# Loading q and k of the next heads in parts, in the non-causal attention layers of a macaron stack

## The chip, the cores and the metric

One core of one Trainium2 chip runs the whole program. The metric is the device time of one execution in microseconds: the median of three runs, beside one further execution that the hardware profiler recorded. All rows come from that execution.

## The reference

Input is a sequence of 2048 tokens with 128 channels. Six layers follow one another, each behind a layer norm and with a residual: a non-causal attention with routed values and outputs, a causal attention, the first layer again, a small feed-forward net, a windowed attention, the feed-forward net again. The change is in the non-causal attention alone, which runs twice, with 16 heads of 64 channels:

```python
q = jnp.einsum('btc,hdc->bhtd', x, Wq)
k = jnp.einsum('btc,hdc->bhtd', x, Wk)
...
scores = jnp.einsum('bhid,bhjd->bhij', q * scale, k)
probs = jax.nn.softmax(scores, axis=-1)
attn = jnp.einsum('bhij,bhjd->bihd', probs, v)
```

So each head has a score matrix of 2048 by 2048, a softmax over its rows, and a product with 2048 values.

## The kernel before, in words

`switch_attention` (line 584) is called twice. A prelude computes q and k of all heads and stores them in DRAM (`qk_dram`) as pairs of fp16 halves, a high and a low part. Then the heads run one after another, through a loop over 32 **steps** each (`steps`, line 586): a step is one chunk c of 512 queries (four chunks, eight steps each) and two tiles of 128 keys. The scores are made with keys on the partitions and queries in the columns, and the kernel keeps two heads in SBUF (`slot` is the head's number modulo 2): `k_a` holds the high half of k twice, `q_a` both halves of q, `q_b` the high half of q and one further row, `k_b` the low half of k (lines 118 and 119).

The further row of `q_b` holds the rows' maxima, which are found ahead of the scores: for a head n + 1, while head n runs, TensorE makes 64 **pieces** (line 734), each 128 queries by 512 keys, ScalarE copies each to SBUF (line 853), VectorE folds them to maxima (lines 948 to 957), and four small transfers per chunk write them into the row (`load_row`, line 649). Piece p goes into step 2 + 30p/64, so pieces 0, 1 and 2 belong to step 2, pieces 3 and 4 to step 3, and piece 48 to step 24 (`at_step`, line 595). Pieces go through two PSUM banks (`work`), so piece p waits until piece p - 2 has been copied.

A step of TensorE (line 813) issues, in this order: the first half of the scores of the step three ahead (lines 755 and 756, in the last three steps those of the next head), a third of the step's pieces, the second half of those scores, the values matmuls of this step's first key tile (lines 773 and 775, sixteen), further pieces, the values of the second key tile, the last pieces. The scores need the exponential of the step before the last to have emptied their bank; the values need VectorE's low part of the probabilities (line 962).

ScalarE's step: at step 0 the copy of the last output of the head before (line 866), at step 2 the high part of that output (line 872), which waits for VectorE to normalise it (line 973, done in VectorE's step 0); then the exponential of the step two ahead (line 859), then the copies of the pieces. VectorE's step: the low part of the step two ahead (line 962), outputs, then the folding of a group of eight pieces.

SP (line 623) issues all these transfers, in one order written out by hand; an instruction that waits holds up all behind it. For head n (line 682): wait until all scores of head n - 1 are issued and done, and load q and k of head n + 1 with six transfers of 256 KB (`load_qk`, line 639: k_a twice, q_a twice, q_b, k_b); maxima of chunk 3 of head n; values of head n + 1 (line 657); fourth output of head n - 1; for heads 1 to 3 and the last a mask; then for chunks 0 to 2 the maxima of head n + 1 and the output of head n (`turn_output`, line 664: wait for the output's low part, line 977, store it to DRAM, wait for the store, read it back in another layout). The third output of head n thus stands in the queue directly in front of the loads for head n + 2.

Each of the six loads adds 16 to a semaphore, the first four to `a_loaded`, the last two to `b_loaded`. TensorE waits for `a_loaded` at piece 0 (line 737) and for `b_loaded` at the first scores of the head (line 748).

Of the kernel before, what the change touches and what calls it, by code (L numbers as in the profile page):

```python
# [20 lines left out]
P = 128  # L21
T, C = 2048, 128
NT = T // P
H, D, E = 16, 64, 8
QC = 512
NCH = T // QC
QB = QC // P
# [27 lines left out]
def build(nc, a, out):  # L55

    ctx = ExitStack()
    with ctx:
# [46 lines left out]
        def scratch(name, shape):  # L105
            return nc.dram_tensor(name, shape, F16, kind="Internal").ap()
# [6 lines left out]
        qk_dram = scratch("qk_dram", (2, 2, H * D, T))  # L113
# [5 lines left out]
        q_a, k_a, q_b, k_b = (halves[:, i] for i in range(4))  # L119
# [27 lines left out]
        sem = {n: ctx.enter_context(nc.semaphore(n)) for n in SIGNALS}  # L147
        past = dict.fromkeys(SIGNALS, 0)
# [435 lines left out]
        def switch_attention():  # L584

            steps = [(c, kt) for c in range(NCH) for kt in range(0, NT, 2)]
            ST = len(steps)
            last_of = {c: max(i for i, s in enumerate(steps) if s[0] == c) for c in range(NCH)}
# [31 lines left out]
            with nc.Block() as block:  # L620

                @block.sync
                def _(sp):
                    v_loaded = (sem["v_loaded0"], sem["v_loaded1"])
                    a_loaded = (sem["a_loaded0"], sem["a_loaded1"])
                    b_loaded = (sem["b_loaded0"], sem["b_loaded1"])
                    o_stored = (sem["o_stored0"], sem["o_stored1"])
                    o_read = (sem["o_read0"], sem["o_read1"], sem["o_read2"], sem["o_read3"])
                    row = (sem["row0"], sem["row1"], sem["row2"], sem["row3"])
                    qk_stored = (sem["qk_stored0"], sem["qk_stored1"], sem["qk_stored2"], sem["qk_stored3"])  # L630

                    def store_qk(j):
                        for w in range(2):
                            g = 2 * j + w
                            sp.wait_ge(sem["qk_lo"], past["qk_lo"] + NCH * (g + 1))
                            for part in range(2):
                                sp.dma_start(qk_dram[w, part, j * P:(j + 1) * P, :], stage[g % 4][part]).then_inc(qk_stored[g % 4], 16)

                    def load_qk(n):
                        s = n % 2  # L640
                        rows = slice(n * D, (n + 1) * D)
                        sp.dma_start(k_a[0:D, s, :], qk_dram[1, 0, rows, :]).then_inc(a_loaded[s], 16)
                        sp.dma_start(k_a[D:P, s, :], qk_dram[1, 0, rows, :]).then_inc(a_loaded[s], 16)
                        sp.dma_start(q_a[0:D, s, :], qk_dram[0, 0, rows, :]).then_inc(a_loaded[s], 16)
                        sp.dma_start(q_a[D:P, s, :], qk_dram[0, 1, rows, :]).then_inc(a_loaded[s], 16)
                        sp.dma_start(q_b[0:D, s, :], qk_dram[0, 0, rows, :]).then_inc(b_loaded[s], 16)
                        sp.dma_start(k_b[0:D, s, :], qk_dram[1, 1, rows, :]).then_inc(b_loaded[s], 16)

                    def load_row(n, c):
                        sp.wait_ge(sem["mx_ready"], past["mx_ready"] + n * NCH + c + 1)  # L650
                        for b in range(QB):
                            t = QB * c + b
                            sp.dma_start(q_b[D:D + 1, n % 2, t * P:(t + 1) * P], mx16[:, t:t + 1],
                                         allow_slow_non_contiguous=True).then_inc(row[c], 16)

                    def load_values(n):
                        sp.dma_start(vpack[:, n % 2, :, 0:2 * D], v_dram[:, n, :].rearrange("(n p) c -> p n c", p=P)).then_inc(v_loaded[n % 2], 16)

                    def load_mask(c, dst, signal):
                        src = mask_dram[c * QC:(c + 1) * QC].rearrange("(g t) h e -> t h g e", t=GT)  # L660
                        for k in range(GT):
                            sp.dma_start(dst[k::GT, :, k * E:(k + 1) * E], src[k]).then_inc(signal, 16)

                    def turn_output(n, c):
                        sp.wait_ge(sem["o_split"], past["o_split"] + n * NCH + c + 1)
                        sp.dma_start(o_dram[n, c * QC:(c + 1) * QC, :].rearrange("(t p) d -> p t d", p=P),
                                     o_hl[:, c % 2]).then_inc(o_stored[c % 2], 16)
                        sp.wait_ge(o_stored[c % 2], past[f"o_stored{c % 2}"] + 16 * (2 * n + c // 2 + 1))
                        sp.dma_start(o_rows[n * GT:(n + 1) * GT, c * NG8 // 4:(c + 1) * NG8 // 4, :],
                                     o_dram[n, c * QC:(c + 1) * QC, :].rearrange("(g t) d -> t g d", t=GT)).then_inc(o_read[c], 16)  # L670

                    moves(sp, store_qk, load_qk)
                    for s in range(2):
                        sp.wait_ge(sem[f"v_stored{s}"], past[f"v_stored{s}"] + 16 * UNITS // 2)
                    load_values(0)
                    load_values(1)
                    for s in range(4):
                        sp.wait_ge(qk_stored[s], past[f"qk_stored{s}"] + 32 * 4)
                    load_qk(1)
                    for c in range(NCH - 1):  # L680
                        load_row(0, c)
                    for n in range(H):
                        if 1 <= n < H - 1:
                            sp.wait_ge(sem["scores_ready"], past["scores_ready"] + n * ST)
                            load_qk(n + 1)
                        load_row(n, NCH - 1)
                        if 1 <= n < H - 1:
                            sp.wait_ge(sem["pv_done"], past["pv_done"] + PV_CREDIT + n * ST)
                            load_values(n + 1)
                        if n > 0:  # L690
                            turn_output(n - 1, NCH - 1)
                        if 1 <= n <= 3:
                            if n == 1:
                                sp.wait_ge(sem["mask_zero"], past["mask_zero"] + 1)
                            load_mask(n - 1, bd_mask[:, (n - 1) * NG8 // 4:n * NG8 // 4, :], sem["mask_loaded"])
                        if n == H - 1:
                            sp.wait_ge(sem["mask_zero"], past["mask_zero"] + 2)
                            load_mask(3, bd_mask3, sem["mask3_loaded"])
                        for c in range(NCH - 1):
                            if n + 1 < H:  # L700
                                load_row(n + 1, c)
                            turn_output(n, c)
                    turn_output(H - 1, NCH - 1)

# [19 lines left out]
                def _(pe):  # L724
# [9 lines left out]
                    def piece(n, slot, p):  # L734
                        i, kc = p // NCH, p % NCH
                        if p == 0:
                            pe.wait_ge(sem[f"a_loaded{slot}"], past[f"a_loaded{slot}"] + 32 * n + (32 if slot else 64))
                        if not (first(n) and p < 2):
                            pe.wait_ge(sem["work_copied"], past["work_copied"] + n * NP + p - 1)
                        pe.matmul(work[p % 2], q_a[:, slot, i * P:(i + 1) * P], k_a[:, slot, kc * QC:(kc + 1) * QC],  # L740
                                  start=True, stop=True).then_inc(sem["work_ready"], 1)

                    def scores(n, slot, i, kk):

                        c, kt = steps[i]
                        kt += kk
                        if kk == 0 and i == 0:
                            pe.wait_ge(sem[f"b_loaded{slot}"], past[f"b_loaded{slot}"] + 16 * n + (16 if slot else 32))
                        if kk == 0 and (i == 0 or steps[i - 1][0] != c):
                            pe.wait_ge(sem[f"row{c}"], past[f"row{c}"] + n * 16 * QB + 16 * QB)  # L750
                        if kk == 0 and not (first(n) and i < 2):
# [291 lines left out]
            for s in range(2):  # L1043
                for name, total in (("pv_stored", 32 * UNITS // 2), ("mix_stored", 64), ("pv_loaded", 16 * UNITS // 2),
                                    ("bd_loaded", 16 * GT * UNITS // 2), ("v_stored", 16 * UNITS // 2), ("v_loaded", 16 * H // 2),
                                    ("a_loaded", 64 * H // 2), ("b_loaded", 32 * H // 2), ("o_stored", 16 * 2 * H)):
                    past[f"{name}{s}"] += total
            for s in range(4):
                past[f"qk_stored{s}"] += 32 * 4
# [851 lines left out]
```

## Time and profile before

| | us |
|---|---|
| median of 3 runs | 4473.5 (4471.22 to 4478.32) |
| the profiled execution | 4471.1 |
| its span, first to last instruction | 4469.4 |
| first and last start of a scores matmul (line 755), both layers | 302.5 and 4158.3 |

Busy shares over the whole span: TensorE's matmuls 86%, VectorE 79%, ScalarE 71%, GpSimd 2%; the mean granted clock of TensorE is 0.935 of full speed. These are means over six layers. How to read the rows: times are microseconds from the span's start; a row of a time line is start, duration, engine, line of the kernel, operation, and in square brackets how long the engine was idle in front of it and what ended that. PE is TensorE, ACT ScalarE, DVE VectorE, SPq the queue of SP's transfers. Durations of neighbours on an engine overlap a little, as each instruction starts before the end of the one ahead of it is drawn; matmuls above all.

### The profile page before, as it was taken

The numbers are of one execution on the slowest core, as the hardware profiler recorded it, in microseconds if no ns is written. First come the engines' busy times: TensorE is split into PE (matmuls) and PEld (weight loads), VectorE is DVE, ScalarE is ACT, GpSimd is POOL, SyncE is SP. The second block draws the span as 40 slices with busy tenths as digits, with TensorE's granted clock in tenths as the row PEclk, the third lists the DMA queues.
The fourth block names the chain that finished last, engine by engine and source line by source line (L and its number), as shares of the span: only waits on it lengthen the run. The fifth ranks groups of instructions, "written<-read, shape, count | busy, mean of one in ns | idle before, by whom it ended". The sixth has DMA issues, their size and how long they took to land. (4 is left out here: it accounts for less than half of the span.)

```text
span 4469.4 us, 83785 instructions
## 1 busy us (share of the span) xinstructions
PE 3863.8 (86%) x34059; PEld 2505.0 (56%) x34059; DVE 3520.7 (79%) x4934; ACT 3187.7 (71%) x5230; POOL 69.3 (2%) x47
## 2 busy tenths in 40 slices
PE   3579899999998979999999974699899899999777
PEld 1236566665665656566666662256566565666665
DVE  6668889888988848888888837588888888898565
ACT  2368788887888648888888842588788788887322
POOL 0000000000000000000000000000000000000011
PEclk8779999999999979999999997799999999999888
DMA  4943432324233100000000017723432423323200
GB/s 115 226 128 35 52 36 38 47 34 52 33 41 44 22 20 1 1 1 1 1 1 1 1 57 191 190 31 36 49 37 32 53 33 47 39 32 37 57 1 10
DMA packets 558591, 208.38 MB, mean 47 GB/s; under 512 B 491888, under 2 KB 527856, under 8 KB 558208
## 3 DMA queue, kind: packets, MB, share of 16 engines
q1 hardware_dynamic: 558208, 203.02, 26.9%
q8 instruction: 271, 4.44, 0.4%
q14 instruction: 112, 0.92, 0.1%
HBM read 114.72 MB, written 88.08 MB: 45 GB/s over the span
## 5 line engine op out<-in xcount | busy, mean ns | idle before, releaser
L962 DVE TENSOR_TENSOR prob<-prob 128x1024 f16<-128x1024 f32 x1024 | 1346.2, 1363 | 273.4 <-ACT prob L859 271.0
L853 ACT ACTIVATE fold<-psum 128x512 f16<-128x512 f32 x2048 | 1205.9, 609 | 313.2 <-PE psum L740 286.1
L773 PE MATMUL psum<-vpack,prob 128*128 128x129 f16 x8192 | 1158.3, 223 | 35.1 <-DVE prob L962 32.3
L775 PE MATMUL psum<-vpack,prob 128*128 128x129 f16 x8192 | 1154.1, 222 | 0.0
L859 ACT ACTIVATE prob<-psum 128x1024 f32<-128x1024 f32 x1024 | 1050.2, 1031 | 24.1 <-PE psum L756 24.1
L740 PE MATMUL psum<-qkv 128*128 128x512 f16 x2048 | 816.8, 403 | 168.1 <-DMA qkv<-qk_dram 138.1
L775 PEld LDWEIGHTS psum<-vpack,prob 128*128 128x128 f16 x8192 | 813.3, 99 | 217.4 <-issue 16.6
L773 PEld LDWEIGHTS psum<-vpack,prob 128*128 128x128 bf16 x8192 | 809.0, 99 | 217.6 <-DVE prob L962 94.9
L756 PE MATMUL psum<-qkv 65*128 65x512 f16 x2048 | 792.0, 387 | 0.0
L755 PE MATMUL psum<-qkv 128*128 128x512 f16 x2048 | 788.7, 385 | 2.9 <-ACT prob L859 2.9
L948 DVE TENSOR_TENSOR fold<-fold 128x2048 f16<-128x2048 f16 (+2 forms) x768 | 598.9, 780 | 70.4 <-ACT fold L853 52.9
L1361 DVE TENSOR_TENSOR prob<-prob 128x1024 f16<-128x1024 f32 (+2 forms) x448 | 373.3, 878 | 45.7 <-ACT prob L1271 24.9
L740 PEld LDWEIGHTS psum<-qkv 128*128 128x128 f16 x2048 | 205.5, 100 | 355.2 <-DMA qkv<-qk_dram 151.9
L1255 ACT ACTIVATE fold<-psum 128x512 f16<-128x512 f32 (+1 forms) x640 | 335.8, 564 | 38.8 <-PE psum L1164 17.1
L1204 PE MATMUL psum<-vpack,prob 128*128 128x129 f16 x2176 | 308.4, 220 | 7.8 <-ACT o_sb L1283 4.2
L1206 PE MATMUL psum<-vpack,prob 128*128 128x129 f16 x2176 | 307.3, 220 | 0.0
L756 PEld LDWEIGHTS psum<-qkv 65*128 65x128 f16 x2048 | 201.4, 98 | 147.3 <-issue 16.0
L755 PEld LDWEIGHTS psum<-qkv 128*128 128x128 f16 x2048 | 202.9, 99 | 119.9 <-issue 6.5
L1160 PE MATMUL psum<-qkv 128*128 128x512 f16 (+1 forms) x640 | 233.6, 371 | 20.8 <-ACT fold L1255 8.9
L1204 PEld LDWEIGHTS psum<-vpack,prob 128*128 128x128 bf16 x2176 | 212.1, 98 | 60.4 <-ACT o_sb L1283 25.9
L1206 PEld LDWEIGHTS psum<-vpack,prob 128*128 128x128 f16 x2176 | 212.8, 98 | 46.7 <-issue 9.9
L1184 PE MATMUL psum<-qkv 65*128 65x512 f16 (+3 forms) x640 | 223.8, 351 | 0.0
(216 smaller groups left out, 4307.7 us busy)
## 6 DMA issues: line engine op xcount, KB each, us to landing
qkv<-qk_dram SPq DMA_DIRECT2D x192, 256.0 KB, 7.0
pv_dram<-arena SPq DMA_DIRECT2D x32, 512.0 KB, 4.3
qk_dram<-fold SPq DMA_DIRECT2D x32, 512.0 KB, 5.2
v_dram<-arena SPq DMA_DIRECT2D x16, 1024.0 KB, 6.6
vpack<-v_dram SPq DMA_DIRECT2D x32, 512.0 KB, 10.4
o_dram<-o_now SPq DMA_DIRECT2D x128, 128.0 KB, 2.1
arena<-o_dram SPq DMA_DIRECT2D x128, 128.0 KB
qk_dram<-qkv SPq DMA_DIRECT2D x16, 512.0 KB, 4.4
```

The source lines that it names most:

```text
L740: pe.matmul(work[p % 2], q_a[:, slot, i * P:(i + 1) * P], k_a[:, slot, kc * QC:(kc + 1) * QC], start=True, stop=True).then_inc(sem["work_r ...
L755: pe.matmul(dst, k_a[:, slot, kt * P:(kt + 1) * P], q_a[:, slot, q], start=True, stop=False)
L756: mm = pe.matmul(dst, k_b[0:D + 1, slot, kt * P:(kt + 1) * P], q_b[0:D + 1, slot, q], start=False, stop=True)
L773: pe.matmul(o_ps[:, b, 0:2 * D + 1], p_hi(i)[:, cols], v, start=kt == 0 and b % 2 == 0, stop=False, skip_group_check=True)
L775: mm = pe.matmul(o_ps[:, b, 0:2 * D + 1], p_lo(i)[:, cols], v, start=False, stop=kt == NT - 1, skip_group_check=True)
L853: act.activation(fold[:, gr % 2, i % 2, kc * QC:(kc + 1) * QC], work[p % 2], ACT.Copy, scale=1.0 / MAX_UNIT).then_inc(sem["work_copied"], 1)
L859: act.activation(prob[:, i % PB, :], sc[i % 2].rearrange("p a b -> p (a b)"), ACT.Exp, scale=SCORE_SCALE).then_inc(sem["exp_done"], 1)
L948: dve.tensor_tensor(buf[:, :, 0:half], buf[:, :, 0:half], buf[:, :, half:2 * half], ALU.max).then_inc(sem["folded"], 1)
L962: dve.tensor_tensor(p_lo(i), prob[:, i % PB, :], p_hi(i), ALU.subtract).then_inc(sem["lo_done"], 1)
L1204: pe.matmul(o_ps[:, b, 0:2 * D + 1], p_hi(i)[:, cols], v, start=kt == 0 and b % 2 == 0, stop=False, skip_group_check=True)
L1206: mm = pe.matmul(o_ps[:, b, 0:2 * D + 1], p_lo(i)[:, cols], v, start=False, stop=end, skip_group_check=True)
L1361: ins = dve.tensor_tensor(p_lo(i)[:, lo:up], prob[:, i % PB, lo:up], p_hi(i)[:, lo:up], ALU.subtract)
```

## The change: what it does

`load_qk` is split. `load_k` has the three transfers of k. `load_q` loads a range of q's chunks of 512 columns with three transfers; inside the loop it takes one chunk at a time, 64 KB a transfer. In the body of head n, q of head n + 2 is loaded by chunk c = 0, 1, 2, each as soon as head n's own scores of that chunk are done, in front of the maxima of that chunk. k and q's last chunk of head n + 2 follow behind the maxima of chunk 2 and a wait for the last scores of head n, in front of the third output's store. They were behind it. The load at the loop's top is gone. Heads 0 and 1 still load whole, now q first.

The semaphores: `a_loaded` counts k_a and q_a's first three chunks, and is waited for at piece 0 as before; `b_loaded` counts k_b, q_b and all of the last chunk, and its wait moves from the first scores to piece 48, the first that reads the last chunk. For heads 0 and 1 the counts are as they were.

```diff
--- before.py
+++ after.py
@@ -636,15 +636,22 @@
                             for part in range(2):
                                 sp.dma_start(qk_dram[w, part, j * P:(j + 1) * P, :], stage[g % 4][part]).then_inc(qk_stored[g % 4], 16)
 
-                    def load_qk(n):
-                        s = n % 2
-                        rows = slice(n * D, (n + 1) * D)
+                    def load_k(n):
+                        s, rows = n % 2, slice(n * D, (n + 1) * D)
                         sp.dma_start(k_a[0:D, s, :], qk_dram[1, 0, rows, :]).then_inc(a_loaded[s], 16)
                         sp.dma_start(k_a[D:P, s, :], qk_dram[1, 0, rows, :]).then_inc(a_loaded[s], 16)
-                        sp.dma_start(q_a[0:D, s, :], qk_dram[0, 0, rows, :]).then_inc(a_loaded[s], 16)
-                        sp.dma_start(q_a[D:P, s, :], qk_dram[0, 1, rows, :]).then_inc(a_loaded[s], 16)
-                        sp.dma_start(q_b[0:D, s, :], qk_dram[0, 0, rows, :]).then_inc(b_loaded[s], 16)
                         sp.dma_start(k_b[0:D, s, :], qk_dram[1, 1, rows, :]).then_inc(b_loaded[s], 16)
+
+                    def load_q(n, c0, c1):
+                        s, rows, cols = n % 2, slice(n * D, (n + 1) * D), slice(c0 * QC, c1 * QC)
+                        loaded = b_loaded[s] if c0 == NCH - 1 else a_loaded[s]
+                        sp.dma_start(q_a[0:D, s, cols], qk_dram[0, 0, rows, cols]).then_inc(loaded, 16)
+                        sp.dma_start(q_a[D:P, s, cols], qk_dram[0, 1, rows, cols]).then_inc(loaded, 16)
+                        sp.dma_start(q_b[0:D, s, cols], qk_dram[0, 0, rows, cols]).then_inc(b_loaded[s], 16)
+
+                    def load_qk(n):
+                        load_q(n, 0, NCH)
+                        load_k(n)
 
                     def load_row(n, c):
                         sp.wait_ge(sem["mx_ready"], past["mx_ready"] + n * NCH + c + 1)
@@ -680,9 +687,6 @@
                     for c in range(NCH - 1):
                         load_row(0, c)
                     for n in range(H):
-                        if 1 <= n < H - 1:
-                            sp.wait_ge(sem["scores_ready"], past["scores_ready"] + n * ST)
-                            load_qk(n + 1)
                         load_row(n, NCH - 1)
                         if 1 <= n < H - 1:
                             sp.wait_ge(sem["pv_done"], past["pv_done"] + PV_CREDIT + n * ST)
@@ -697,8 +701,15 @@
                             sp.wait_ge(sem["mask_zero"], past["mask_zero"] + 2)
                             load_mask(3, bd_mask3, sem["mask3_loaded"])
                         for c in range(NCH - 1):
+                            if n + 2 < H:
+                                sp.wait_ge(sem["scores_ready"], past["scores_ready"] + n * ST + last_of[c] + 1)
+                                load_q(n + 2, c, c + 1)
                             if n + 1 < H:
                                 load_row(n + 1, c)
+                            if n + 2 < H and c == NCH - 2:
+                                sp.wait_ge(sem["scores_ready"], past["scores_ready"] + (n + 1) * ST)
+                                load_k(n + 2)
+                                load_q(n + 2, NCH - 1, NCH)
                             turn_output(n, c)
                     turn_output(H - 1, NCH - 1)
 
@@ -734,7 +745,9 @@
                     def piece(n, slot, p):
                         i, kc = p // NCH, p % NCH
                         if p == 0:
-                            pe.wait_ge(sem[f"a_loaded{slot}"], past[f"a_loaded{slot}"] + 32 * n + (32 if slot else 64))
+                            pe.wait_ge(sem[f"a_loaded{slot}"], past[f"a_loaded{slot}"] + 64 + 128 * (n // 2))
+                        if i == NT - QB and kc == 0:
+                            pe.wait_ge(sem[f"b_loaded{slot}"], past[f"b_loaded{slot}"] + 32 + 112 * (n // 2))
                         if not (first(n) and p < 2):
                             pe.wait_ge(sem["work_copied"], past["work_copied"] + n * NP + p - 1)
                         pe.matmul(work[p % 2], q_a[:, slot, i * P:(i + 1) * P], k_a[:, slot, kc * QC:(kc + 1) * QC],
@@ -744,8 +757,6 @@
 
                         c, kt = steps[i]
                         kt += kk
-                        if kk == 0 and i == 0:
-                            pe.wait_ge(sem[f"b_loaded{slot}"], past[f"b_loaded{slot}"] + 16 * n + (16 if slot else 32))
                         if kk == 0 and (i == 0 or steps[i - 1][0] != c):
                             pe.wait_ge(sem[f"row{c}"], past[f"row{c}"] + n * 16 * QB + 16 * QB)
                         if kk == 0 and not (first(n) and i < 2):
@@ -1043,7 +1054,7 @@
             for s in range(2):
                 for name, total in (("pv_stored", 32 * UNITS // 2), ("mix_stored", 64), ("pv_loaded", 16 * UNITS // 2),
                                     ("bd_loaded", 16 * GT * UNITS // 2), ("v_stored", 16 * UNITS // 2), ("v_loaded", 16 * H // 2),
-                                    ("a_loaded", 64 * H // 2), ("b_loaded", 32 * H // 2), ("o_stored", 16 * 2 * H)):
+                                    ("a_loaded", 64 + 128 * (H // 2 - 1)), ("b_loaded", 32 + 112 * (H // 2 - 1)), ("o_stored", 16 * 2 * H)):
                     past[f"{name}{s}"] += total
             for s in range(4):
                 past[f"qk_stored{s}"] += 32 * 4
```

## Rows read from the trace of the kernel before

**Rows 1.** Table of waits: engine, line, what for: us in total, times, longest us.

```profile
PE psum L740 <- DMA qkv<-qk_dram: 138.1, 28, 7.0
```

**Rows 2.** Time line of TensorE, one boundary: start us, us, engine line, [idle before].

```profile
692.61 0.38 PE L756 MATMUL psum<-qkv 65*128 65x512 f16 x1
...
704.56 0.38 PE L756 MATMUL psum<-qkv 65*128 65x512 f16 x1
...
708.77 0.58 PE L740 MATMUL psum<-qkv 128*128 128x512 f16 x1 [3.83 <-DMA qkv<-qk_dram]
...
712.43 0.38 PE L755 MATMUL psum<-qkv 128*128 128x512 f16 x1
```

**Rows 3.** Time line of ScalarE, the same boundary.

```profile
706.77 0.42 ACT L872 ACTIVATE o_now<-o_now 128x256 f16<-128x256 f32 x1 [3.38 <-DVE o_now L973]
707.10 1.00 ACT L859 ACTIVATE prob<-psum 128x1024 f32<-128x1024 f32 x1
709.40 0.60 ACT L853 ACTIVATE fold<-psum 128x512 f16<-128x512 f32 x1 [1.29 <-PE psum L740]
```

**Rows 4.** Time line of VectorE, the same boundary.

```profile
704.60 1.29 DVE L962 TENSOR_TENSOR prob<-prob 128x1024 f16<-128x1024 f32 x1
...
714.17 1.39 DVE L962 TENSOR_TENSOR prob<-prob 128x1024 f16<-128x1024 f32 x1 [4.71 <-ACT prob L859]
```

**Rows 5.** Time line of ScalarE, high part of the last output, six heads.

```profile
386.09 0.42 ACT L872 ACTIVATE o_now<-o_now 128x256 f16<-128x256 f32 x1 [3.38 <-DVE o_now L973]
...
785.02 0.42 ACT L872 ACTIVATE o_now<-o_now 128x256 f16<-128x256 f32 x1 [3.36 <-DVE o_now L973]
...
1023.84 0.42 ACT L872 ACTIVATE o_now<-o_now 128x256 f16<-128x256 f32 x1 [3.38 <-DVE o_now L973]
...
1502.02 0.42 ACT L872 ACTIVATE o_now<-o_now 128x256 f16<-128x256 f32 x1 [3.43 <-DVE o_now L973]
...
2991.04 0.42 ACT L872 ACTIVATE o_now<-o_now 128x256 f16<-128x256 f32 x1 [3.39 <-DVE o_now L973]
...
4110.34 0.42 ACT L872 ACTIVATE o_now<-o_now 128x256 f16<-128x256 f32 x1 [3.75 <-DVE o_now L973]
```

**Rows 6.** Time line of TensorE, the same wait three heads later.

```profile
947.30 0.61 PE L740 MATMUL psum<-qkv 128*128 128x512 f16 x1 [6.69 <-DMA qkv<-qk_dram]
```

**Rows 7.** Time line of SP's queue (DMA issues), the boundary of rows 2.

```profile
689.32 2.41 SPq L653 DMA_DIRECT2D qkv<-mx  x4
697.65 0.37 SPq L666 DMA_DIRECT2D o_dram<-o_now  x1
...
699.96 0.50 SPq L642 DMA_DIRECT2D qkv<-qk_dram  x1
```

**Rows 8.** Lines 643 and 647: issues (ns min/median/max) and time to landing.

```profile
L643 SPq DMA_DIRECT2D qkv<-qk_dram x32: 596/597/976, 109.7 to 4025.0; - x32
...
DMA to landing us min/median/max: 4.2/6.1/7.2
...
L647 SPq DMA_DIRECT2D qkv<-qk_dram x32: 590/597/602, 112.2 to 4027.7; - x32
...
DMA to landing us min/median/max: 6.2/12.3/13.5
```

**Rows 9.** Time line of TensorE, steps 2 to 4 of the last head, both layers.

```profile
1501.19 0.23 PE L773 MATMUL psum<-vpack,prob 128*128 128x129 f16 x1 [0.62 <-DVE prob L962]
...
1503.40 0.39 PE L755 MATMUL psum<-qkv 128*128 128x512 f16 x1 [1.13 <-ACT prob L859]
...
1505.19 0.38 PE L755 MATMUL psum<-qkv 128*128 128x512 f16 x1
...
4109.51 0.23 PE L773 MATMUL psum<-vpack,prob 128*128 128x129 f16 x1 [0.93 <-DVE prob L962]
...
4111.72 0.44 PE L755 MATMUL psum<-qkv 128*128 128x512 f16 x1 [1.13 <-ACT prob L859]
...
4114.97 0.57 PE L755 MATMUL psum<-qkv 128*128 128x512 f16 x1
```

## Prediction

> **What bounds the kernel now.** I read the table of waits first, then the time lines of the four engines around one change of head, then the same place in other heads. The table names one wait on a load: TensorE in front of L740, the first of the 64 "max" matmuls (pieces) of the next head, 28 times, 138.1 us, 4.93 us each [rows 1]. Fourteen heads of two layers make 28: those whose q and k are loaded inside the loop.
>
> The boundary that I work through is at 700 to 714 us. The last scores matmul of the old head starts at 692.61 and is done by 693.0; TensorE comes to the first piece in step 2 of the new body, after the scores matmul of 704.56, so at 704.78, and gets it at 708.77, 3.83 us idle; step 3 begins at 712.43 [rows 2]. The matmuls behind the wait are slow: 0.58 us at 708.77, where the same shape takes 0.38 at 712.43, so the granted clock is at its lower level (1.2 of 2.4 GHz) for a part of step 2.
>
> Beside it a second chain runs, which no load can shorten. ScalarE stands until 706.77 for VectorE's normalised output (call this moment E), makes its high part, then the exponential of 707.10 (1.00 us), then the copy of a piece (0.60 us) [rows 3]. VectorE delivers the low part for step 2 (704.60 plus 1.29 us: 705.9) just before E, and is then idle 4.71 us until 714.17 [rows 4]. VectorE is thus no bound here; it waits for what waits for the load.
>
> Is a microsecond of earlier landing a microsecond of time? From the piece's start to the next E it is 785.02 - 708.77 = 76.25 us after a stall of 3.83, and 1023.84 - 947.30 = 76.54 after one of 6.69 [rows 2, 5, 6]. The rest of the head does not absorb the stall; it passes on whole.
>
> **Why the load is late.** SP works its queue in order. The row loads of chunk 2 go at 689.32 (2.4 us, so SP is free by 691.8), then SP stands for the third output, stores it at 697.65, waits for that store, reads it back, and only at 699.96 issues the six loads of the head after [rows 7]. The scores that free the buffers were done at 693.0: 7 us are lost to the order alone, and two q transfers stand in front of the semaphore's full count.
>
> **The change, part by part.**
>
> The loads of k move in front of the store. Their wait is met at 693.0, SP is free, so the first goes at 693.0 and the second about 0.6 us later (that is what an issue takes), 693.6. The second load of today's six lands a median of 6.1 us, at most 7.2 us, after its issue [rows 8], which gives 699.7 to 700.8, against 704.78 where it is wanted. Upper bound from the slowest of the six, whose median is 12.3 and maximum 13.5 us: 705.9 to 707.1 [rows 8]. Even 705.9 costs nothing, for the values of step 2 wait until 705.9 anyway. I take 6.1, as the same transfer in the same place of the order. Stall removed: all 28.
>
> q's first three chunks are 64 KB transfers behind scores of the running head, up to a head's length before they are wanted; three chunks times three issues, at 0.6 us at most, lie in stretches in which SP waits for row maxima. Price 0; the cover would have to shrink by tens of microseconds to show. The last chunk of q and k's second half now have a wait of their own, at piece 48 (step 24) instead of at the scores; 22 steps behind the first piece. Price 0. The waits on TensorE are as many as before. For heads 0 and 1 the order inside the group of six changes, in the prelude and in a head that is no part of the 28. Price 0.
>
> What stands behind the new waits: the third output's store. Six issues of 0.6 us from 693.0 end at 696.6, before the 697.65 at which its data are ready, so the issue is not late; its landing may be, behind 960 KB. All that follows it on SP (row loads of chunk 3, values) is wanted in the second half of the next head. Price 0, upper bound among the rivals.
>
> **What is late next.** With the piece at 704.78, TensorE does it and the second half of the scores (some 0.6 us, to 705.4), waits for the low part (705.9), does values, piece 1 and values to 707.0 or 707.2 (0.9 us of values is half a step without pieces [rows 9]), and then needs a work bank for piece 2, which the copy of piece 0 frees: E + 0.33 (high part, 706.77 to 707.10) + 1.0 (exponential) + 0.6 (copy) by the durations drawn, a little less as neighbours overlap, and 0.2 for the piece. So step 3 begins at E + 2.1. From step 3 to the next E it is 785.02 - 712.43 = 72.6 us [rows 2, 5]. A head then takes 74.7 us. Those are some 31 steps, 2.3 us each; ScalarE's exponential and two copies (1.0 + 2 x 0.6 = 2.2 us at most) keep pace, and VectorE meets step 3 with the same work done as now, so I keep the 72.6.
>
> **The sum.** From E of the first boundary to E behind the last, 14 heads take 1115.9 us in the first layer and 1119.3 in the second [rows 5]: 79.83 a head. Gain before the clock: 28 x (79.83 - 74.7) = 143.6 us.
>
> Against it stands the clock. Behind the change TensorE still idles in that stretch, from 705.4 to 705.9 and from 707.2 to 708.6. The trace has the same chain without a load twice, at the step into each layer's last head [rows 9]: idle 0.62 and 1.13 in the first layer, and the step that follows takes 1505.19 - 1503.40 = 1.79 us; idle 0.93 and 1.13 in the second, and there the matmul of 4111.72 is slow (0.44) and the step takes 3.25. A fall costs 1.5 us, and it came once in two. My idle sum, 0.5 + 1.4 = 1.9, lies between theirs, 1.75 and 2.06. The price is bounded by none (0) and all 28 (42 us); I take a quarter, 7 falls, 10 us, since a single idle time of that size did nothing in the first of them. The Trainium skill's page "TensorE: Matmul & The Clock Gate" says in "A second HAM failure mode: psum-queue depth-cycling" that brief idles between groups of matmuls which cycle through PSUM banks make the clock swing, as piece 2's wait would; by that the gain would be 102 us. Its section "HAM oscillation" ties the fall to waits for transfers; by that it would be 144. The rows hold one case of each.
>
> 143.6 - 10 = 133 us. The profiled execution took 4471.1 us (1.7 around its span), so it would become 4338; it lies 2.4 us under the median of the runs shown, 4473.5, which gives **4340 us**.
>
> **The rivals.**
>
> A, the clock falls at each boundary: for it the second layer's case, against it the first's. 143.6 - 42 = 102 us: 4372. Chance 0.12.
>
> B, SP comes to k no earlier, because something in front (the row maxima of chunk 2, the earlier store) holds it until 700: only the shorter group counts, k lands 6.1 us after 700.5, at 706.6 in place of 708.77: 2.2 x 28 = 60 us, 4413. Against it, 691.8 [rows 7]. At its worst nothing changes. Chance 0.05.
>
> C, VectorE becomes the bound: with its 4.71 us gone, a lag at the head's end could push E later. Half of 143.6 would be left: 4402. Against it: at step 3 it stands as now, and 76.25 beside 76.54. Chance 0.05.
>
> D, slower: the store of the third output lands so late behind 960 KB that SP gives the row loads of chunk 3 too late for the scores of step 21, 18 x 2.3 us behind 712.43, at 754. Today SP is through with the group in front of them at 703.6 (six issues from 699.96). It decides from a delay of about 40 us, each further microsecond costs 28, and the gain of 5.1 a head has to be eaten first; at 47 us it would be 4473.5 + 28 x (7 - 5.1) = 4527. Against it: the whole group of six lands within 17 us. Chance 0.03.
>
> **How the numbers follow.** The forecast has 0.75; its own range is 4326 (no fall, step 3 at E + 2.0) to 4352 (half fall). The range runs from 4325 to 4390: it takes in A, and leaves out B, C and D, 0.13. A measurement tells about 0.2%, 9 us, from no change. Faster 0.96 (forecast, A, C and most of B), same 0.01 (the end of B), slower 0.03 (D).
>
> **What would show it.** Right: no wait of L740 on a load; k's issue some 7 us ahead of the third output's store; the high part of the last output still waited for by 3.4 us; step 3 at 2.1 us behind E; 74 to 76 us from E to E; a fall of the clock at few boundaries. Wrong: a wait of L740 or L755 on another load, an E to E of over 77 us with the clock up, or a slower head elsewhere than at the boundary.

## The result, and the profile after

The changed kernel takes 4339.5 us, the median of four runs (4338.1 to 4341.9), against 4472.4 for the kernel before, measured beside it. The ratio is 0.970, 95% interval 0.969 to 0.972. The profiled execution's span is 4340.2 us against 4469.4.

The lines have moved: pieces are now L753, scores L766 and L767, values L784, copies of pieces L864, the high part of an output L883, VectorE's low part L973 (in the kernel before, L973 was the normalised output, which is now L984). In SP's queue L641 and L642 are the two loads of `k_a`, L660 the row loads, L673 an output's store and L676 its read-back. First the table of waits, with the columns of [rows 1]; behind it the same two rows of the kernel before.

```profile
ACT o_now L883 <- DVE o_now L984: 113.3, 38, 3.7
...
PE psum L753 <- ACT fold L864: 65.3, 90, 7.8
```

```profile
ACT o_now L872 <- DVE o_now L973: 112.1, 38, 3.7
PE psum L740 <- ACT fold L853: 27.2, 62, 8.3
```

The wait of a piece on a load is gone altogether. What is left in front of L753 are waits for copies: 65.3 us in 90 places, where the kernel before had 27.2 us in 62, so 28 more, as many as there are boundaries. ScalarE still waits for the normalised output, 113.3 us against 112.1.

SP's queue at a boundary, to be held against [rows 7]:

```profile
669.74 2.44 SPq L660 DMA_DIRECT2D qkv<-mx  x4
673.45 0.49 SPq L641 DMA_DIRECT2D qkv<-qk_dram  x1
673.99 1.33 SPq L642 DMA_DIRECT2D qkv<-qk_dram  x1
...
678.12 0.40 SPq L673 DMA_DIRECT2D o_dram<-o_now  x1
680.95 0.29 SPq L676 DMA_DIRECT2D arena<-o_dram  x1
685.19 2.46 SPq L660 DMA_DIRECT2D qkv<-mx  x4
```

The row loads of chunk 2 are through at 672.2. SP then stands for the last scores, and k goes at 673.45, 4.7 us ahead of the store at 678.12. Its read-back follows 2.8 us later, at 680.95; the row loads behind it go at 685.19, when the maxima allow, and not later for the store, though the store took 2.8 us to its read-back where it took 2.0 before (697.65 to 699.62). Now k's second transfer, issue and time to landing:

```profile
L642 SPq DMA_DIRECT2D qkv<-qk_dram x32: 596/597/1332, 112.8 to 3893.8; - x32
...
DMA to landing us min/median/max: 4.5/4.7/6.9
```

With the median of 4.7 us, the issue of 673.99 lands at 678.7. TensorE comes to the first piece at 685.25, so the load is some 6.5 us early. TensorE's time line there, and at the next boundary, where the clock fell:

```profile
685.25 0.38 PE L753 MATMUL psum<-qkv 128*128 128x512 f16 x1
...
686.45 0.23 PE L784 MATMUL psum<-vpack,prob 128*128 128x129 f16 x1 [0.38 <-DVE prob L973]
...
689.15 0.39 PE L753 MATMUL psum<-qkv 128*128 128x512 f16 x1 [1.40 <-ACT fold L864]
689.37 0.38 PE L766 MATMUL psum<-qkv 128*128 128x512 f16 x1
...
763.94 0.61 PE L753 MATMUL psum<-qkv 128*128 128x512 f16 x1 [1.41 <-ACT fold L864]
764.34 0.63 PE L766 MATMUL psum<-qkv 128*128 128x512 f16 x1
```

Piece 0 runs where it stands in the program. Then TensorE waits 0.38 us for the low part, and 1.40 us in front of piece 2 for the bank that piece 0's copy frees. Step 3 begins at 689.37. At the next boundary the same two idle times (0.40 and 1.41) are followed by matmuls of 0.61 and 0.63 us. The granted clock of two such stretches (columns: busy us and count of TensorE's matmuls, weight loads, VectorE, ScalarE, GpSimd, then clock, transfers' share, GB/s):

```profile
688.00:690.00 2.00, 0.85 (x4) 0.40 (x5) 1.84 (x2) 2.00 (x4) 0.00 (x0) 1.00 0.17 28
...
764.00:766.00 2.00, 2.00 (x5) 0.68 (x6) 0.77 (x1) 1.78 (x4) 0.00 (x0) 0.50 1.18 36
```

It is 1.00 in the first and 0.50, the lower of the two levels, in the second. Last the heads' pace, read as [rows 5] were, at E:

```profile
387.78 0.42 ACT L883 ACTIVATE o_now<-o_now 128x256 f16<-128x256 f32 x1 [3.41 <-DVE o_now L984]
...
687.27 0.42 ACT L883 ACTIVATE o_now<-o_now 128x256 f16<-128x256 f32 x1 [3.42 <-DVE o_now L984]
...
762.07 0.42 ACT L883 ACTIVATE o_now<-o_now 128x256 f16<-128x256 f32 x1 [3.44 <-DVE o_now L984]
...
838.56 0.42 ACT L883 ACTIVATE o_now<-o_now 128x256 f16<-128x256 f32 x1 [3.43 <-DVE o_now L984]
...
1438.86 0.42 ACT L883 ACTIVATE o_now<-o_now 128x256 f16<-128x256 f32 x1 [3.43 <-DVE o_now L984]
...
2931.40 0.42 ACT L883 ACTIVATE o_now<-o_now 128x256 f16<-128x256 f32 x1 [3.43 <-DVE o_now L984]
...
3982.21 0.42 ACT L883 ACTIVATE o_now<-o_now 128x256 f16<-128x256 f32 x1 [3.75 <-DVE o_now L984]
```

687.27 to 762.07 is 74.8 us, the length of nearly every head; 762.07 to 838.56, the one with the fall, is 76.5. Over both layers 14 heads take 1051.1 and 1050.8 us, 75.07 a head. The clock fell at four of the 28 boundaries.

### The profile page after: what moved, and what is told of

Same layout as the page of the kernel before. It is cut to its first block and busy times, and to the rows that moved or that the text cites. A ratio compares the mean times of both kernels' runs of the same rounds, so it can differ in the third digit from the quotient of the medians.

```text
span 4340.2 us, 84067 instructions
## 1 busy us (share of the span) xinstructions
PE 3827.9 (88%) x34059; PEld 2478.5 (57%) x34059; DVE 3523.5 (81%) x4934; ACT 3181.4 (73%) x5230; POOL 69.3 (2%) x47
## 5 line engine op out<-in xcount | busy, mean ns | idle before, releaser
L973 DVE TENSOR_TENSOR prob<-prob 128x1024 f16<-128x1024 f32 x1024 | 1348.6, 1365 | 136.0 <-ACT prob L870 131.5
L864 ACT ACTIVATE fold<-psum 128x512 f16<-128x512 f32 x2048 | 1202.0, 610 | 184.5 <-PE psum L753 158.4
L784 PE MATMUL psum<-vpack,prob 128*128 128x129 f16 x8192 | 1137.3, 220 | 46.8 <-DVE prob L973 44.0
L786 PE MATMUL psum<-vpack,prob 128*128 128x129 f16 x8192 | 1133.2, 220 | 0.0
L784 PEld LDWEIGHTS psum<-vpack,prob 128*128 128x128 bf16 x8192 | 797.2, 98 | 235.7 <-DVE prob L973 118.9
L786 PEld LDWEIGHTS psum<-vpack,prob 128*128 128x128 f16 x8192 | 802.2, 98 | 205.4 <-issue 1.5
L753 PE MATMUL psum<-qkv 128*128 128x512 f16 x2048 | 799.6, 394 | 68.1 <-ACT fold L864 65.3
L767 PE MATMUL psum<-qkv 65*128 65x512 f16 x2048 | 782.3, 382 | 0.0
L766 PE MATMUL psum<-qkv 128*128 128x512 f16 x2048 | 777.9, 380 | 2.7 <-ACT prob L870 2.5
L753 PEld LDWEIGHTS psum<-qkv 128*128 128x128 f16 x2048 | 202.2, 99 | 248.8 <-ACT fold L864 147.1
L1215 PE MATMUL psum<-vpack,prob 128*128 128x129 f16 x2176 | 308.3, 220 | 7.9 <-ACT o_sb L1294 4.3
L1217 PE MATMUL psum<-vpack,prob 128*128 128x129 f16 x2176 | 307.3, 220 | 0.0
L767 PEld LDWEIGHTS psum<-qkv 65*128 65x128 f16 x2048 | 198.9, 97 | 140.0 <-issue 3.5
L766 PEld LDWEIGHTS psum<-qkv 128*128 128x128 f16 x2048 | 201.0, 98 | 121.0 <-ACT prob L870 3.9
L1215 PEld LDWEIGHTS psum<-vpack,prob 128*128 128x128 bf16 x2176 | 212.1, 98 | 60.5 <-ACT o_sb L1294 25.9
L1217 PEld LDWEIGHTS psum<-vpack,prob 128*128 128x128 f16 x2176 | 212.9, 98 | 46.7 <-issue 9.9
```

The costliest lines, as they stand in the source:

```text
L766: pe.matmul(dst, k_a[:, slot, kt * P:(kt + 1) * P], q_a[:, slot, q], start=True, stop=False)
L767: mm = pe.matmul(dst, k_b[0:D + 1, slot, kt * P:(kt + 1) * P], q_b[0:D + 1, slot, q], start=False, stop=True)
L784: pe.matmul(o_ps[:, b, 0:2 * D + 1], p_hi(i)[:, cols], v, start=kt == 0 and b % 2 == 0, stop=False, skip_group_check=True)
L786: mm = pe.matmul(o_ps[:, b, 0:2 * D + 1], p_lo(i)[:, cols], v, start=False, stop=kt == NT - 1, skip_group_check=True)
L864: act.activation(fold[:, gr % 2, i % 2, kc * QC:(kc + 1) * QC], work[p % 2], ACT.Copy, scale=1.0 / MAX_UNIT).then_inc(sem["work_copied"], 1)
L973: dve.tensor_tensor(p_lo(i), prob[:, i % PB, :], p_hi(i), ALU.subtract).then_inc(sem["lo_done"], 1)
```

## The experiments

All times are medians of four runs or more; the kernel before took 4471.6 to 4472.4 beside them. The last column is the mean of the 28 heads from E to E; where the high part stands at step 4, it goes from one normalised output (the end of the VectorE row that E waits for) to the next.

| kernel | us | ratio to before (95%) | waits of pieces on loads, us | head, us |
|---|---|---|---|---|
| changed | 4339.5 | 0.970 (0.969 to 0.972) | none | 75.07 |
| the order alone | 4339.4 | 0.970 (0.969 to 0.972) | none | 74.96 |
| the chunks alone | 4367.1 | 0.977 (0.975 to 0.978) | 69.6 | 76.2 |
| no loads in the loop | 4338.5 | 0.970 (0.969 to 0.972) | none | 74.96 |
| high part at step 4 | 4284.3 | 0.958 (0.956 to 0.960) | none | 73.3 |
| before, high part at step 4 | 4468.4 | 0.999 (0.998 to 1.001) | 138.4 | 79.8 |
| k behind the row loads | 4582.2 | 1.025 (1.023 to 1.026) | 241.0 | 83.6 |
| the order alone, high part at step 4 | 4284.9 | 0.958 (0.957 to 0.960) | none | 73.3 |

### The order alone

The kernel before, with its group of six whole transfers moved in front of the third output's store.

```diff
-                        if 1 <= n < H - 1:
-                            sp.wait_ge(sem["scores_ready"], past["scores_ready"] + n * ST)
-                            load_qk(n + 1)
                         load_row(n, NCH - 1)
...
                                 load_row(n + 1, c)
+                            if n + 2 < H and c == NCH - 2:
+                                sp.wait_ge(sem["scores_ready"], past["scores_ready"] + (n + 1) * ST)
+                                load_qk(n + 2)
                             turn_output(n, c)
```

> The group of six whole transfers (k twice, q twice, q_b, k_b, 256 KB each, as in the kernel before) stands in front of the third output's store; q is not cut into chunks. Theory (the order alone made the load late): the fourth transfer is issued 1.8 us behind the last scores of the old head and lands a median of 7.6 us later, some 2 us ahead of the first piece, so no wait of a piece on a load, heads of 74.7 to 75.1 us, and 4336 to 4348 us. Rival (the smaller group made it: 512 KB ahead of the first piece in place of 1 MB): waits of a piece on a load stay, 2 us or more in most heads, and the time lies at 4390 to 4430 us.

It is as fast as the changed kernel, 4339.4 us, without a wait on a load. The place in SP's order is the whole of the gain; cutting q brings nothing here, and the rival, the smaller group, is refuted. The fourth transfer, put at 7.6 us from issue to landing, takes a median of 5.6. This kernel also keeps the old order inside the group for heads 0 and 1, so that reordering shows no price either.

### The chunks alone

The changed kernel with k and q's last chunk back behind the store.

```diff
                     for n in range(H):
+                        if 1 <= n < H - 1:
+                            sp.wait_ge(sem["scores_ready"], past["scores_ready"] + n * ST)
+                            load_k(n + 1)
+                            load_q(n + 1, NCH - 1, NCH)
                         load_row(n, NCH - 1)
...
-                            if n + 2 < H and c == NCH - 2:
-                                sp.wait_ge(sem["scores_ready"], past["scores_ready"] + (n + 1) * ST)
-                                load_k(n + 2)
-                                load_q(n + 2, NCH - 1, NCH)
                             turn_output(n, c)
```

> q's first three chunks are loaded early as in the changed kernel, but k and the last chunk stay behind the third output's store, where the loads stood before. k's second transfer then lands about 6.1 us after an issue 6.3 us ahead of E (E: ScalarE's start on the high part of the last output), so at about E - 0.2, 1.8 us later than the first piece wants it. Theory (step 3 starts at the later of E + 2.1 and what the landing allows): a wait of 1.5 to 2 us on the load in most heads, yet step 3 at E + 2.1 to E + 2.6, and 4340 to 4365 us, the upper end if the clock falls at more boundaries. Rival (the price of rival B in the prediction: only as much is won as the load lands earlier, 2.2 us a head): 4405 to 4420 us.

4367.1 us: 2 us above the theory's range, and 38 under the rival's. The waits on loads, in total, times and longest, then two of them in TensorE's time line, then ScalarE's high parts around these two heads:

```profile
PE psum L753 <- DMA qkv<-qk_dram: 69.6, 28, 4.3
```

```profile
932.29 0.61 PE L753 MATMUL psum<-qkv 128*128 128x512 f16 x1 [4.30 <-DMA qkv<-qk_dram]
...
1385.09 0.39 PE L753 MATMUL psum<-qkv 128*128 128x512 f16 x1 [1.98 <-DMA qkv<-qk_dram]
```

```profile
929.82 0.42 ACT L883 ACTIVATE o_now<-o_now 128x256 f16<-128x256 f32 x1 [3.37 <-DVE o_now L984]
...
1009.10 0.42 ACT L883 ACTIVATE o_now<-o_now 128x256 f16<-128x256 f32 x1 [3.37 <-DVE o_now L984]
...
1384.93 0.42 ACT L883 ACTIVATE o_now<-o_now 128x256 f16<-128x256 f32 x1 [3.37 <-DVE o_now L984]
...
1459.83 0.42 ACT L883 ACTIVATE o_now<-o_now 128x256 f16<-128x256 f32 x1 [3.40 <-DVE o_now L984]
```

Where the load keeps TensorE 1.98 us, landing 0.2 us after E (1384.93), the head takes 1459.83 - 1384.93 = 74.9 us: the wait costs nothing, for the chain through E would have held step 3 anyway. Where it lands 2.5 us after E (929.82) the head takes 79.3 us. Thirteen of the 28 heads took 75.1 us or less with waits of 1.5 to 2.2 us. In the other fifteen the load landed 0.04 to 2.5 us after E, mostly later than I had put it, and in twelve of them the clock was then at its lower level. The other three show the price of the landing alone; the longest wait among them:

```profile
3179.53 0.42 ACT L883 ACTIVATE o_now<-o_now 128x256 f16<-128x256 f32 x1 [3.38 <-DVE o_now L984]
3181.27 0.39 PE L753 MATMUL psum<-qkv 128*128 128x512 f16 x1 [3.57 <-DMA qkv<-qk_dram]
3255.97 0.42 ACT L883 ACTIVATE o_now<-o_now 128x256 f16<-128x256 f32 x1 [3.38 <-DVE o_now L984]
```

It lands 1.74 us after E, and the head takes 76.4 us, 1.6 more than the 74.8 of the changed kernel. The other two land 0.65 and 1.25 us after E and take 75.3 and 75.9. So what lands later than some 0.2 us behind E costs its own length, and a wait may stand in the table, 1.5 to 2 us long and thirteen times over, without any worth.

### No loads

The changed kernel without the loads of the loop; TensorE's waits for them are lowered to the loads that are left, and the heads work on stale q and k.

```diff
-                            if n + 2 < H:
-                                sp.wait_ge(sem["scores_ready"], past["scores_ready"] + n * ST + last_of[c] + 1)
-                                load_q(n + 2, c, c + 1)
...
-                                load_k(n + 2)
-                                load_q(n + 2, NCH - 1, NCH)
```

> All loads of q and k inside the loop are left out, with their waits; heads 2 to 15 compute with q and k of heads 0 and 1. Theory (the loads are hidden whole in the changed kernel, and the residue is E's chain and the clock): the same waits of pieces on copies, heads of 74.7 to 75.1 us, 4332 to 4345 us. Rival (the loads still cost, through transfers of rows, values and outputs that share the rings): 4300 to 4325 us.

4338.5 us. Its waits are those of the changed kernel, here with this kernel's lines:

```profile
ACT o_now L876 <- DVE o_now L977: 113.4, 38, 3.7
...
PE psum L746 <- ACT fold L857: 67.1, 90, 8.3
```

So the loads cost nothing that can be measured, neither as a wait nor through other transfers. The residue of the boundary is not theirs.

### The high part later

The changed kernel with one number altered in ScalarE's program.

```diff
-                            if i == 2 and not first(n):
+                            if i == 4 and not first(n):
                                 output_hi(n - 1, NCH - 1)
```

> The changed kernel with one line moved: ScalarE makes the high part of the last output at step 4 of the next head, not at step 2, so the exponentials and copies of steps 2 and 3 no longer wait for E. Theory (E's chain is what sets the boundary now): the wait of about 3.4 us of ScalarE is gone, piece 2 no longer waits for a bank, step 3 starts about 1.6 us earlier, the clock stays up; 30 boundaries x 1.6 plus 7 us for the falls: 4280 to 4300 us. Rival (VectorE is the bound now, 71 of 75 us a head): step 3 is earlier but the low parts are later by as much at the head's end, and the time stays within 10 us of 4340.

4284.3 us, 55 us under the changed kernel. VectorE's normalised output at one boundary, and TensorE there:

```profile
682.57 0.42 DVE L984 TENSOR_TENSOR o_now<-o_sb,o_rec 128x256 f32<-128x256 f32 x1
```

```profile
682.20 0.23 PE L784 MATMUL psum<-vpack,prob 128*128 128x129 f16 x1 [0.42 <-DVE prob L973]
...
683.34 0.38 PE L753 MATMUL psum<-qkv 128*128 128x512 f16 x1
683.55 0.38 PE L766 MATMUL psum<-qkv 128*128 128x512 f16 x1
```

The output is ready at 683.0 as ever, but nobody stands for it. Of the two idle times in front of step 3 only the first is left (0.42), and step 3 begins 0.6 us after E, at 683.55, in place of 2.1. Every head takes 73.1 to 73.7 us, and the clock did not fall at any boundary of either layer. A stretch in the middle of a head shows what is left:

```profile
689.00:755.00 66.00, 64.92 (x639) 42.70 (x636) 63.06 (x77) 60.50 (x95) 0.00 (x0) 1.00 0.28 42
```

TensorE's matmuls are busy for 64.9 of 66 us, at full clock. The rival, VectorE as the bound at 4340, is refuted by the time. VectorE is busy for 63.1 of the 66 us, so it is not far from being one.

### The high part later in the kernel before

The same number altered in the kernel before.

> The kernel before, with ScalarE's high part of the last output at step 4 in place of step 2, and nothing else. Theory (two chains run beside each other into step 3, and in the kernel before the load's is the later one at all 28 boundaries): the waits of pieces on the load stay, 28 and about 138 us, and the time stays within 10 us of the kernel before, some 3 us less for the two boundaries without a load. Rival (the two waits add up, so E's chain is worth its 48 to 55 us in any kernel): 4415 to 4425 us.

```profile
PE psum L740 <- DMA qkv<-qk_dram: 138.4, 28, 6.7
```

4468.4 us, no change that could be told. The 55 us are there to be had only once the load is out of the way. The two chains do not add; the later one counts.

### k later still

The changed kernel with the group behind the row loads of chunk 3.

```diff
                         load_row(n, NCH - 1)
+                        if 1 <= n < H - 1:
+                            sp.wait_ge(sem["scores_ready"], past["scores_ready"] + n * ST)
+                            load_k(n + 1)
+                            load_q(n + 1, NCH - 1, NCH)
...
-                            if n + 2 < H and c == NCH - 2:
-                                sp.wait_ge(sem["scores_ready"], past["scores_ready"] + (n + 1) * ST)
-                                load_k(n + 2)
-                                load_q(n + 2, NCH - 1, NCH)
```

> The changed kernel with k and the last chunk of q even later than in the kernel before: behind the row loads of chunk 3, while q's other chunks are early. k's second transfer is then issued 0.9 us after E and lands at about E + 7. Theory (behind E + 0.2 each microsecond of landing is a microsecond of the head): step 3 at E + 10.7, heads of 83 us, 28 x 8.4 us more than in the changed kernel: 4560 to 4590 us, slower than the kernel before although it has a smaller burst of loads. Rival (the early chunks of q carry the gain, k hides in the rest of the head): under 4450 us.

SP's queue at one boundary, TensorE's wait there, and ScalarE's high parts at the head's two ends:

```profile
471.48 2.41 SPq L660 DMA_DIRECT2D qkv<-mx  x4
473.93 0.60 SPq L641 DMA_DIRECT2D qkv<-qk_dram  x1
474.57 0.60 SPq L642 DMA_DIRECT2D qkv<-qk_dram  x1
```

```profile
480.30 0.61 PE L753 MATMUL psum<-qkv 128*128 128x512 f16 x1 [8.61 <-DMA qkv<-qk_dram]
```

```profile
473.53 0.42 ACT L883 ACTIVATE o_now<-o_now 128x256 f16<-128x256 f32 x1 [3.40 <-DVE o_now L984]
...
556.75 0.42 ACT L883 ACTIVATE o_now<-o_now 128x256 f16<-128x256 f32 x1 [3.37 <-DVE o_now L984]
```

k's second transfer goes 1.0 us after E (473.53), lands 6.8 after E, and the head takes 83.2 us. In all 4582.2 us, 243 more than the changed kernel, where 235 had been worked out from the landing. Earlier chunks of q are no help to a late k.

### Both small edits

The order alone, with the high part at step 4.

> The order alone (whole group of six in front of the store, q not cut) together with ScalarE's high part at step 4. Theory (cutting q into chunks brings nothing once the load is 2 us early): the same as the changed kernel with the high part at step 4, 4280 to 4290 us, no fall of the clock. Rival (with step 3 no longer held by E, the landing of the fourth transfer 2 us ahead of the first piece is too tight): waits of pieces on the load come back, 4295 to 4320 us.

4284.9 us, the same as with the chunks, and again no fall. Four lines of the kernel before, three of them moved (and set to head n + 2) and one altered, give everything that these runs found.

## Why the prediction was right, and where it was not

**What bounds.** The load's lateness was the order of SP's queue: moving the group alone brought all, and removing the loads brought no more. The two q transfers in front of the semaphore's full count, which the prediction names beside the order, did not have to go.

**The load's new time.** k was put at 693.0, 13.8 us ahead of E, and goes 13.8 us ahead of it (673.45 against 687.27). The sign that the prediction named for it, "some 7 us ahead of the third output's store", was a slip: by its own numbers, 693.0 and 697.65, that is 4.7 us, as measured; the 7 us are to the old issue. The landing was put at 6.1 us after issue, from the second of six transfers, and measured 4.7. This term was too long, and had no weight.

**What is late next.** Step 3 was put at E + 2.1 and stands at 689.37 - 687.27 = 2.1. A head without a fall was put at 74.7 us and takes 74.8. The experiment with the high part at step 4 shows that this chain sets it: once it is taken away, most heads take 73.2 to 73.3 us.

**The clock.** Seven falls of 1.5 us were put in, 10 us; there were four of 1.7 us, 7 us. The idle times in front of step 3 are the same at boundaries with and without a fall, so the rows did not let one tell which would fall; "a quarter" was a choice, and a little high. Two kernels with the same idle times, the order alone and the one without loads, fell at two of the 28 each. The Trainium skill's page "TensorE: Matmul & The Clock Gate" has it, in "A second HAM failure mode: psum-queue depth-cycling", that brief idles at PSUM banks make the clock swing: the trace agrees in kind, for the fall comes behind the wait for a bank (1.41 us, clock 0.50) and is gone where that wait is gone, but it is 4 of 28 and not all. The prediction's other reading, that falls go with waits for transfers and the gain is 144 us, missed these four: no wait on a transfer stands in front of them.

**The sum.** 28 x (79.83 - 75.07) = 133 us in the heads, against 133 forecast. The spans differ by 129.2: outside those heads the profiled execution of the changed kernel is 4 us longer (the first E 1.7 us later, 3.5 more between the layers, 1.1 less at the end). The first high part of head 0 starts at 329.8 us in the kernel before and at 333.2 in the kernel before with the high part at step 4, two programs that are alike up to there; it starts at 331.5 in the changed one. The stretch between the layers takes 1492.5 us in the changed kernel and 1487.4 in the chunks alone, whose prelude is the same; before it was 1489.1. So both differences are within the spread of one execution, and not the change's. The medians differ by 132.9.

That 4340 and 4339.5 agree so closely is luck in part. Heads without a fall came out 0.1 us longer than forecast, some 3 us over 28, and the falls 3 us cheaper in all; the two misses offset one another.

**Where it failed: the price of rival B.** The prediction gave a k that comes 2.2 us earlier than before, but behind the store, a gain of 2.2 x 28 = 60 us and 4413. The chunks alone are that case, and took 4367. The step that failed is "only the shorter group counts": it read 76.25 and 76.54 as a law for every landing, but those rows have landings of 2.0 and 4.9 us after E. The chain through E, which the same text counts for the forecast, hides what lands before E + 0.2, and B's own landing, 706.6, lies 0.2 us ahead of E (706.77). What the chunks alone lost came from landings later than that, and from falls of the clock. The forecast did not use that price.

**The other rivals.** A would have had 28 falls, and there were four. C put 4402, which 4339.5 excludes, and the high part at step 4 went lower still. Of D nothing showed: the row loads of chunk 3 went within 0.03 us of their maxima, at every head.

## What to carry to other kernels

A late load is often an early load in the wrong place of a queue: look up when its buffers were free (here 7 us before the issue) before making it smaller. Two waits that end in the same step don't add, so neither the length nor the count of a wait gives its worth; follow the other chain to that step, price the gain down to it, and then look whether one line can move that chain too. An instruction that waits for another engine's late result (ScalarE for VectorE's normalised output) holds up the work behind it on its own engine, here ScalarE's exponentials and copies of steps 2 and 3. Moving it two steps later gave 55 us; places further behind were not tried.

## What the runs showed of the hardware that was not expected

The same 256 KB transfer takes longer in some places of the queue than in others. The second k transfer takes a median of 4.7 us from issue to landing in front of the store, 5.7 right behind the row loads (k later still), and 6.6 right behind the store's read-back (the chunks alone). What in those places delays it was not tried by itself.

A fall of the clock is not settled by the idle times in front of it: 0.38 and 1.40 us at the one boundary, 0.40 and 1.41 at the next, the clock 1.00 and 0.50. Nor does the length of a single idle time settle it: in the chunks alone the clock stayed at 1.00 behind the idle 3.57 us in front of 3181.27, and fell to 0.50 behind one of 1.88 us in front of 697.93. In the changed kernel a fall cost the head 1.6 to 2.0 us.

```profile
697.93 0.61 PE L753 MATMUL psum<-qkv 128*128 128x512 f16 x1 [1.88 <-DMA qkv<-qk_dram]
```
